# First stage rescheduled over the engines, and the thirteenth projection step taken in two banks

### Which function is being tuned?

```python
x = L0_attn_x                                    # (4, 4096, 1024) f32
xn = _layernorm(x, axis=-1)
s = _L0_attn_ref(xn, Wqkv, bqkv, Wproj, bproj)   # qkv = xn @ Wqkv.T; softmax over the 4 sequences; @ Wproj.T
g = _silu(_L0_ffn_ref(xn, sel_w, sel_b, comp_w, comp_b))
# ffn: 8 selector outputs and 8 component outputs for each of 1024 columns; the component of the largest selector
x = x + s * g
```

### Which lines change?

Tiles 0 to 3 go on as before (scaled on ScalarE, copied by VectorE), but in another order: the root of the next tile stands ahead of the scaling of this one, VectorE does its four copies behind all four statistics, tiles 2 and 3 are turned into banks of a slot instead of `aux`, and the count of warm-up matmuls changes. From tile 4 on GpSimd scales the tile (`scale_tile`, a subtraction and a multiplication by per-partition scalars, f32 to bf16) and ScalarE copies the turned tile out of PSUM (`tile_copy`); VectorE keeps the statistics and the inverse root. GpSimd scales tiles 4 to 15 between the issue of piece 5 and that of piece 6. Pieces 0 to 5 are issued behind input tiles 1 to 6 instead of 2 to 7. The transposes of tiles 4 to 15 stand behind other units. At the end of the q, k and v blocks TensorE waits for each slot by itself instead of for all evictions. Projection step 13 joins the steps that are computed, finished and stored in halves of one bank.

```diff
@@ -53,7 +53,7 @@
     return [(h - 107) // 4] if h >= 107 and (h - 107) % 4 == 0 else []
 
 
-LAST_PARTS = [(14, 0, 512), (14, 512, 512), (15, 0, 512), (15, 512, 256), (15, 768, 256)]
+LAST_PARTS = [(13, 0, 512), (13, 512, 512), (14, 0, 512), (14, 512, 512), (15, 0, 512), (15, 512, 256), (15, 768, 256)]
 
 
 def group_order():
@@ -95,17 +95,20 @@
     return 24 + (c - 2) * 12 + comp * 4 + tb
 
 
+TURNED = {(0, 2): (4, 5), (0, 3): (6,), (0, 4): (7,), (1, 0): (8,), (1, 1): (9,), (1, 3): (10,), (1, 4): (11,),
+          (2, 0): (12,), (2, 1): (13,), (2, 3): (14,), (2, 4): (15,)}
+ROOTS = {(0, 1): (6,), (0, 2): (7,), (0, 3): (8,), (0, 4): (9,), (0, 5): (10,), (1, 0): (11,), (1, 2): (12,),
+         (1, 3): (13,), (1, 5): (14,), (2, 0): (15,)}
+
+
 def turned_behind(tb, i):
 
-    return 4 * tb + 4 + i if i < 4 and tb < 3 else None
-
-
-def scaled_ahead(tb, i):
-
-    t = 4 * tb + {1: 6, 2: 7, 4: 8, 5: 9}.get(i, NT)
-    if tb == 0:
-        t = {0: 5, 2: 6, 3: 7, 4: 8, 5: 9}.get(i, NT)
-    return t if t < NT else None
+    return TURNED.get((tb, i), ())
+
+
+def roots_ahead(tb, i):
+
+    return ROOTS.get((tb, i), ())
 
 
 def build_program():
@@ -175,8 +178,11 @@
 
         return slot("p", 13)[:, 0:n] if at == 768 else slot("p", p)[:, at:at + n]
 
-    def aux_bank(i):
-        return aux[:, (i % 2) * 512:(i % 2) * 512 + 512]
+    def tile_bank(t):
+
+        if t in (2, 3):
+            return qkv_bank(t).bitcast(BF16)
+        return aux[:, (t % 2) * 512:(t % 2) * 512 + 512].bitcast(BF16)
 
     def sem(name):
         return es0.enter_context(nc.semaphore(name))
@@ -193,6 +199,8 @@
     rsq_ok = sem("rsq_ok")
     rs_ok = sem("rs_ok")
     xn_ok = sem("xn_ok")
+    xp_ok = sem("xp_ok")
+    trs_out = sem("trs_out")
     tr_pe = sem("tr_pe")
     tr_out = sem("tr_out")
     w_in = [sem(f"w_in{i}") for i in range(NRING)]
@@ -221,6 +229,13 @@
     out_ok = sem("out_ok")
     o_done = [sem("o_done0"), sem("o_done1")]
 
+    def scaled_wait(e, t):
+
+        if t < 4:
+            e.wait_ge(xn_ok, t + 1)
+        else:
+            e.wait_ge(xp_ok, t - 3)
+
     def rows_of(t):
         return t // 4, slice((t % 4) * 128, (t % 4) * 128 + 128)
 
@@ -228,7 +243,7 @@
         for t in range(NT):
             nn, rows = rows_of(t)
             if t >= NXT:
-                e.wait_ge(xn_ok, t - NXT + 1)
+                scaled_wait(e, t - NXT)
             e.dma_start(out=xt[:, t % NXT, :], in_=x_h[nn, rows, :]).then_inc(x_in[t % NXT], 16)
             if t == 3:
                 e.dma_start(out=bt[:], in_=bt_h).then_inc(bt_in, 16)
@@ -250,16 +265,16 @@
                 e.dma_start(out=abuf[hh * 64:hh * 64 + 64, j % 2, :],
                             in_=aw_h[n // 2, n % 2, 2 * c + hh].rearrange("m b -> (m b)").unsqueeze(0).broadcast_to(
                                 (64, 2048))).then_inc(ab_in[j % 2], 16)
-        for p in range(14):
+        for p in range(13):
             store_rows(e, p)
             if p < 8:
                 load_rows(e, p + 8)
         for i, (p, at, n) in enumerate(LAST_PARTS):
-            e.wait_ge(out_ok, 15 + i)
-            e.dma_start(out=out_h[7, :, (p - 14) * 1024 + at:(p - 14) * 1024 + at + n],
-                        in_=outs[:, p - 14, at:at + n]).then_inc(o_done[p - 14], 16)
+            e.wait_ge(out_ok, 14 + i)
+            e.dma_start(out=out_h[p // 2, :, (p % 2) * 1024 + at:(p % 2) * 1024 + at + n],
+                        in_=outs[:, p % 2, at:at + n]).then_inc(o_done[p % 2], 16)
         e.wait_ge(o_done[0], 16 * 9)
-        e.wait_ge(o_done[1], 16 * 10)
+        e.wait_ge(o_done[1], 16 * 11)
 
     def load_rows(e, p):
         e.dma_start(out=xre[:, p % 8, :],
@@ -282,10 +297,10 @@
                 e.matmul(psum[2][:, 512:1024], ident[:], prod[:, 3, 0:512], start=True, stop=True)
 
         def tile_transposes(t):
-            e.wait_ge(xn_ok, t + 1)
-            if t >= 2:
-                e.wait_ge(tr_out, t - 1)
-            bank = aux_bank(t).bitcast(BF16)
+            scaled_wait(e, t)
+            if t >= 6:
+                e.wait_ge(trs_out, t - 5)
+            bank = tile_bank(t)
             for k in range(KC):
                 tr = e.transpose(bank[:, k * 128:(k + 1) * 128], xnb[:, t % 2, k * 128:(k + 1) * 128], ident[:])
             tr.then_inc(tr_pe, 1)
@@ -317,6 +332,7 @@
         def slot_wait(kind, at):
             g = GROUP_AT[kind, at] - 3
             if g < 0:
+                e.wait_ge(qkv_out, NQKV - 6 + 2 * (g + 3) + 2)
                 return
             kind, at = GROUPS[g]
             if kind == "c":
@@ -342,14 +358,15 @@
             return mm
 
         def last_matmuls():
-            i = PIECE_AT["p", NC - 1]
-            weight_wait(i)
             for p, at, n in LAST_PARTS:
+                i = PIECE_AT["p", p // 2]
+                if p == 14 and at == 0:
+                    weight_wait(i)
                 if at == 768:
                     e.wait_ge(gate_ok, 14)
                 elif at == 0:
                     slot_wait("p", p)
-                ps, tok = last_part(p, at, n), (p - 14) * 1024 + at
+                ps, tok = last_part(p, at, n), (p % 2) * 1024 + at
                 for k in range(KC):
                     mm = e.matmul(ps, weight(i)[:, k, :], attnT[:, k, tok:tok + n],
                                   start=(k == 0), stop=(k == KC - 1))
@@ -357,18 +374,20 @@
 
         e.wait_ge(const_ok, 6)
         e.wait_ge(warm_ok, 1)
-        warm_up(18)
+        warm_up(28)
         for t in range(4):
             tile_transposes(t)
-            warm_up(4 if t < 3 else 6)
+            warm_up((5, 5, 1, 3)[t])
         for tb in range(4):
-            e.wait_ge(tr_out, 4 * tb + 4)
+            if tb == 0:
+                e.wait_ge(tr_out, 4)
+            else:
+                e.wait_ge(trs_out, 4 * tb)
             for i in range(6):
                 if tb == 0:
                     weight_wait(i)
                 qkv_matmuls(i // 3, i % 3, tb)
-                t = turned_behind(tb, i)
-                if t is not None:
+                for t in turned_behind(tb, i):
                     tile_transposes(t)
         for c in range(2, NC):
             for comp in range(3):
@@ -379,7 +398,6 @@
                         chunk_scores(0)
                     if (comp, tb) == (1, 2):
                         chunk_scores(c - 1)
-        e.wait_ge(qkv_out, NQKV)
         for h in range(NH):
             half_matmuls("s", h, xnT).then_inc(s_pe, 1)
             if h == 0:
@@ -388,9 +406,9 @@
             for oc in proj_after(h):
                 if oc == 0:
                     e.wait_ge(av_ok, 32)
-                if oc < NC - 1:
-                    half_matmuls("p", 2 * oc, attnT).then_inc(proj_pe, 1)
-                    half_matmuls("p", 2 * oc + 1, attnT).then_inc(proj_pe, 1)
+                for p in (2 * oc, 2 * oc + 1):
+                    if p < 13:
+                        half_matmuls("p", p, attnT).then_inc(proj_pe, 1)
         last_matmuls()
 
     def scalar_program(e):
@@ -404,6 +422,11 @@
                 e.wait_ge(tr_pe, t - 1)
             e.activation(xnb[:, t % 2, :], xt[:, t % NXT, :], AF.Identity, scale=rstd[:, t:t + 1],
                          bias=nmr[:, t:t + 1]).then_inc(xn_ok, 1)
+
+        def tile_copy(t):
+            e.wait_ge(tr_pe, t + 1)
+            e.activation(xnT[:, :, t * 128:(t + 1) * 128], tile_bank(t).rearrange("p (k b) -> p k b", k=KC),
+                         AF.Identity).then_inc(trs_out, 1)
 
         def qkv_evict(c, comp, tb):
             u = qkv_unit(c, comp, tb)
@@ -441,18 +464,22 @@
         e.wait_ge(const_ok, 6)
         e.activation(std[:, NT:NT + 1], eps_t[:], AF.Sqrt)
         square_root(0)
-        for t in range(5):
+        square_root(1)
+        for t in range(2):
             normalize(t)
-            square_root(t + 1)
+            square_root(t + 2)
+        normalize(2)
+        normalize(3)
+        square_root(4)
+        square_root(5)
         e.wait_ge(bt_in, 16)
         for tb in range(4):
             for i in range(6):
-                t = scaled_ahead(tb, i)
-                if t is not None:
-                    normalize(t)
-                    if t + 1 < NT:
-                        square_root(t + 1)
+                for t in roots_ahead(tb, i):
+                    square_root(t)
                 qkv_evict(i // 3, i % 3, tb)
+                for t in turned_behind(tb, i):
+                    tile_copy(t)
         for c in range(2, NC):
             for comp in range(3):
                 for tb in range(4):
@@ -478,6 +505,8 @@
         def inverse_root(t):
             e.wait_ge(std_ok, t + 1)
             e.reciprocal(rstd[:, t:t + 1], std[:, t:t + 1]).then_inc(rsq_ok, 1)
+            if t >= 4:
+                return
             e.wait_ge(rsq_ok, t + 1)
             e.scalar_tensor_tensor(out=nmr[:, t:t + 1], in0=mv[:, t, 0:1], scalar=-1.0, in1=rstd[:, t:t + 1],
                                    op0=ALU.mult, op1=ALU.mult).then_inc(rs_ok, 1)
```

(49 more changed lines are left out.)

### Where does the old version spend its time?

How to read it: one execution, slowest core, us unless ns; L and a number is a source line. 1 busy time by engine, 2 the same in 40 slices (tenths; PEclk the granted TensorE clock), 3 DMA queues, 4 the chain that set the end, 5 groups by cost and what they waited for, 6 DMA issues and landing times.

```text
span 1152.7 us, 14439 instructions; the slowest of 8 cores (1149.2 to 1152.7 us)
## 1 busy us (share of the span) xinstructions
PE 1127.5 (98%) x5314; PEld 514.8 (45%) x5420; DVE 641.2 (56%) x603; ACT 269.3 (23%) x293; POOL 86.1 (7%) x171
## 2 busy tenths in 40 slices
PE   6899999999999999999999999999999999999998
PEld 3444444444444444444444444444444444444444
DVE  6632212466646673766467457656673655455556
ACT  4643333311131112112211221122112211111111
POOL 1010000000000000000000000000000000000000
PEclk9999999999999999999999999999999999999999
DMA  9482222243333343333333334333342225443512
GB/s 245 124 199 44 39 38 31 39 80 73 55 74 61 58 74 63 70 60 74 55 55 66 63 57 81 55 74 65 55 74 37 37 37 119 101 81 86 101 45 109
DMA packets 36868, 85.17 MB, mean 74 GB/s; under 512 B 5568, under 2 KB 5952, under 8 KB 36800
## 3 DMA queue, kind: packets, MB, share of 16 engines
q0 software_dynamic: 23040, 41.95, 25.2%
q1 hardware_dynamic: 13760, 42.30, 12.5%
HBM read 117.52 MB, written 8.65 MB: 109 GB/s over the span
## 4 chain that ended last, share of the span: by engine, by line
PE 95%; DMA 3%; issue 1%; DVE 1%; ACT 0%; DVEq 0%; ACTq 0%; SPq 0%; POOLq 0%
PE slot L340 80%; PE slot L298 14%; DMA xt<-x 1%; DMA ring<-w 1%; PE aux L308 1%; PE aux L290 0%; DVE abuf L585 0%; DMA out<-abuf 0%; DVE abuf L571 0%; DVE abuf L589 0%; ACT xnb L405 0%; DVE abuf L575 0%; ACT vA L414 0%; DVE bn L473 0%; DVE bn L474 0%
## 5 line engine op out<-in xcount | busy, mean ns | idle before, releaser
L340 PE MATMUL slot<-xnT,ring 128*128 128x512 bf16 x4013 | 880.8, 379 | 5.4 <-ACT vA L414 1.0
L340 PEld LDWEIGHTS slot<-xnT,ring 128*128 128x128 bf16 x4096 | 400.6, 98 | 484.7 <-issue 1.9
L435 ACT ACTIVATE Cb<-slot,bt 128x1024 bf16<-128x1024 f32 x112 | 124.7, 1113 | 661.8 <-PE slot L340 661.8
L535 DVE SCALAR_TENSOR_TENSOR mask<-slot,bt,Mx 128x1024 uint16<-128x1024 f32 x112 | 143.7, 1283 | 165.7 <-PE slot L340 165.7
L548 DVE COPY_PREDICATED Fg<-mask,Cb 128x1024 bf16<-128x1024 uint16 x112 | 137.4, 1227 | 161.6 <-ACT Cb L435 161.6
L298 PE MATMUL slot<-xnT,ring 128*128 128x512 bf16 x750 | 168.8, 381 | 7.5 <-DMA ring<-w 5.9
L643 POOL DMA_DIRECT2D ring<-w x160 | 84.6, 529 | 1006.5 <-PE slot L340 813.3
L538 DVE SCALAR_TENSOR_TENSOR Mx<-slot,bt,Mx 128x1024 f32<-128x1024 f32 x112 | 143.8, 1284 | 12.8 <-DVE mask L535 1.4
L298 PEld LDWEIGHTS slot<-xnT,ring 128*128 128x128 bf16 x768 | 74.2, 98 | 97.1 <-issue 12.4
L496 DVE TENSOR_TENSOR prod<-qk 128x2048 bf16<-128x2048 bf16 x32 | 37.0, 1220 | 106.6 <-ACT qk L414 101.3
L414 ACT ACTIVATE qk<-slot,bt 128x512 bf16<-128x512 f32 x64 | 43.9, 686 | 69.5 <-PE slot L298 69.5
(11 more groups left out here) (39 smaller groups left out, 136.9 us busy)
## 6 DMA issues: line engine op xcount, KB each, us to landing
ring<-w POOLq DMA_DIRECT2D x160, 256.0 KB, 4.1
abuf<-awgt SPq DMA_DIRECT2D x64, 256.0 KB, 5.0
xt<-x SPq DMA_DIRECT2D x16, 512.0 KB, 11.6
xre<-xf SPq DMA_DIRECT2D x16, 512.0 KB, 7.5
out<-abuf SPq DMA_DIRECT2D x14, 512.0 KB, 3.8
out<-abuf SPq DMA_DIRECT2D x3, 256.0 KB, 2.0
awgt<-Aw SPq DMA_DIRECT2D x8, 32.0 KB, 1.9
out<-abuf SPq DMA_DIRECT2D x2, 128.0 KB, 1.9
```

What stands on the lines that cost most here:

```text
L340: mm = e.matmul(ps[:, q * 512:(q + 1) * 512], weight(i)[:, k, :], rows[:, k, tok:tok + 512], start=(k == 0), stop=(k == KC - 1))
L435: e.activation(dst, slot("c", h)[:], AF.Identity, bias=bt[:, col:col + 1]).then_inc(c_out, 1)
L535: e.scalar_tensor_tensor(out=mask[:, n % 2, :], in0=ps[:], scalar=bt[:, col:col + 1], in1=Mx[:, half, :], op0=ALU.add, op1=ALU.is_gt).then ...
```

### How long did it take before?

| | us |
|---|---|
| median of 3 runs | 1155.05 (1153.68 to 1155.29) |
| the profiled execution | 1154.23, span of its slowest core 1152.7 |
| spans of the 8 cores | 1149.2 to 1152.7, granted clock 0.999 to 1.000 of full speed |
| TensorE busy | 1127.5 (98%) |
| VectorE, ScalarE, GpSimd busy | 641.2, 269.3, 86.1 |
| chain that ended last | TensorE 95%, DMA 3%, issue 1%, VectorE 1% |

### Faster or slower?

Change in run time: +0.38%.

The changed kernel took 1159.47 us at the median, the kernel before 1155.17 us: a ratio of 1.0038, with a 95% interval of 1.0027 to 1.005. It is slower by 0.4%, 4.3 us, where faster by 4.3 us was forecast. The profiled execution took 1159.13 us, the span of its slowest core is 1157.4 us and the spans of all cores lie between 1156.5 and 1157.4 us.

The account below looks back on a forecast made before the run. TensorE, busy nearly throughout, was taken as the bound, so only its waits could move the end. The gains 2.3 + 0.6 + 1.0 + 0.4 = 4.3 us gave 1150.7 us, range 1147.8 to 1153.9.

Parts of the forecast that it names:

- the price of GpSimd's instruction: First stage: scaling 1024 elements on GpSimd would take 1.1 us at the memset's rate of 0.53 us for 512.
- The rival: First stage: GpSimd's scaling at 4 us a tile ends near 67 us, total about 1160 us; slower case 0.09.
- The case slower by over 0.2%: Whole kernel: the change makes it slower by over 0.2%, as if GpSimd's scaling is slow; chance 0.09.
- TensorE waiting for each slot by itself ahead of the selector steps: Before the selector steps: TensorE's wait for the last eviction goes, 1.0 us.
- a shorter tail: Tail: halving projection step 13 lets VectorE's last parts start some 0.4 us sooner.
- The sixth weight piece, piece 5: First stage: issued behind input tile 6, piece 5 lands sooner, 2.3 us taken, with a floor of about 1.5 us.
- Half of the low clock: First stage, 38 to 44 us: of 1.3 us lost to TensorE's lowered clock, 0.6 us comes back.
- ScalarE's trade of a scaling for a copy: First stage: ScalarE swaps a scaling for a copy of like size, off the path, no gain counted.
- the two terms of the first stage: First stage: piece 5 sooner, 2.3 us, and half of the low clock back, 0.6 us.

Follow-up runs that it names:

- the parts outside the first stage alone: Kernel before with only the selector steps waiting for each slot by itself and projection step 13 done in two banks: 1153.57 us, ratio 0.9988.

### Why was the prediction wrong?

**The cause.** The kernel became 4.3 us slower because GpSimd needs 3.78 us to scale one tile of 128x1024, and does twelve in a row, 45.4 us between 21.3 and 66.8 us; with the scaling on VectorE, in the same order, TensorE turns the last of them at 59.4 us. TensorE waits 7.9 us for tiles that GpSimd scales; in the kernel before it waited for scaled tiles only for the first four. With only the scaling moved to VectorE, where it takes 0.81 us a tile, the changed kernel took 1150.66 us, 0.34% less than before instead of 0.38% more. With only GpSimd's scaling put into the kernel before, that took 1163.6 us, 0.77% more. With half of the columns on GpSimd (2.2 us a tile) the changed kernel took 1151.2 us.

**The step that failed** is the price of GpSimd's instruction. The forecast's sum has no term for the scaling on GpSimd. No row of the kernel before had this arithmetic on GpSimd; the prediction took the rate of a memset (512 elements in 0.53 us, so 1.1 us for 1024). The measured 3.78 us is 3.4 times that. The rival had been written down almost as it came: at 4 us a tile the twelve would end near 67 us and the time be about 1160 us; measured were 66.8 us and 1159.47 us. The case slower by over 0.2% was given a chance of 0.09, with nothing but the memset as a price. What was left out is a limit: the prediction's own start near 19 us and need near 59 us leave twelve tiles 40 us, an estimate of 3.3 us a tile; with the start and the end that the traces later showed, 21.3 and 59.4 us, it is 3.2 us. Above that, by this estimate, TensorE waits. The time of a write of constants does not say on which side of that limit an instruction falls that reads f32, does two operations with scalars per partition and converts.

The Trainium skill warns of it: GPSIMD Engine Reference, section 4.1, sends elementwise work to VectorE, as GpSimd is about 2 times slower with two inputs and "roughly line-rate" with one. The traces agree with the direction, not with the figures: with one input tensor GpSimd took 3782 ns where VectorE took 814 ns, 4.6 times as much. From the figure of the Trainium skill, GPSIMD Engine Reference, section 3.1, 4497 ns for a two-input addition of 2048 elements, one tile would be estimated at 2.2 us, which would have kept up; the measurement decides.

**The rest of the sum held, in part by luck.** The forecast of 1150.7 us is what the change takes when VectorE does the scaling, 1150.66 us. By its terms:

- TensorE waiting for each slot by itself ahead of the selector steps was to give 1.0 us, and a shorter tail 0.4 us. These parts alone in the kernel before gave 0.12%, 1.4 us (0.3 to 2.3); TensorE's wait of 1.0 us is gone, and the tail is 0.5 us shorter. Right. In the one profile of the changed kernel the tail was not shorter, and six of its eight cores waited there for stores. Why the stores took longer stays open (on the slowest core 5.0 us median for 512 KB, 3.8 us before), since those of the kernel with these parts alone took 5.2 us and its tail was shorter.
- The sixth weight piece, piece 5, was to come 2.3 us sooner, and 1.5 us at the least, because it is issued behind input tile 6 instead of 7 and tile 6 had arrived by 18.3 us. Mis-sized: with the scaling on VectorE its unit starts at 35.57 us on the slowest core, before at 36.32 us, 0.75 us sooner (over the cores at 34.7 to 35.7 us against 34.6 to 36.7 us). What failed is the assumption that tile 6 would keep its time. With the pieces issued earlier it comes later, so that piece 5 is issued at 21.66 us, before at 21.87 us; over the eight cores at a mean of 20.9 us against 21.8 us. The DMA engines are full in both orders (a share of 1.02 to 1.04 over 20 to 32 us), so a likely reason is that the earlier pieces take their share from the input; no run separates this.
- Half of the low clock was to come back, 0.6 us. On the slowest core it was more: before, it ran at 0.93 and 0.78 of full speed over 32 to 38 and 38 to 44 us, which is 1.7 us (0.07 and 0.22 of 6 us each), behind the wait of 2.03 us for piece 5; with the scaling on VectorE no core's clock falls in that stretch. But only that one of the eight cores of the profile had a low clock there. Another waited 2.21 us at the same place and kept 1.00, so the wait alone does not bring it.

Together the two terms of the first stage were forecast at 2.9 us. At the first score matmuls the last of the cores (75.6 us) leads the last of before (77.9 us) by 2.3 us, but the mean of the cores leads by only 0.6 us (75.2 against 75.8 us), each in one execution. The medians, 1150.66 us against 1153.57 us with the parts outside the first stage alone, leave 2.9 us for the first stage if the parts add up, which was not run. How this divides between the weights and the clock stays open.

**ScalarE's trade of a scaling for a copy** was rightly held to be off the path: the copy takes 1.02 us, the scaling took 1.24 us, and with the scaling on VectorE TensorE never waits for ScalarE behind tile 3.

### What carries over to other kernels?

Before work is moved to an idle engine, work out the most that one instruction may take there before it sets the pace: from its first possible start to the consumer's need of the last, divided by the count. If no row shows that operation on that engine, the price is open, and the chance given to the slow case has to reflect that; the rate of a memset is no stand-in for arithmetic. One engine's free time in a stage counts by the longest instruction it would have to fit in a row, not by its share of the span (7% for GpSimd before). A transfer that is issued behind another's arrival does not keep its old times once the issues move: before counting on an earlier release, ask what else then shares the engines (here the arrival that was to release piece 5 at 18.3 us came at 21.7 us).

### What did the hardware show that was not expected?

- GpSimd's subtraction and multiplication by per-partition scalars, f32 to bf16, took 3768 to 3785 ns for 128x1024 in two kernels, on all eight cores, whether VectorE was taking statistics (up to 56 us) or idle (from then on). The same on VectorE took 811 to 814 ns, and ScalarE's scaled identity 1240 ns.
- 512 columns took GpSimd 2062 to 2343 ns with VectorE scaling the other half at the same time, more than half of 3782 ns, and one of VectorE's twelve took 984 ns instead of 547 ns. Whether that is the two engines meeting or a fixed cost of the instruction was not taken apart.
- The first stage's end differs between the cores of the kernel before by 3.4 us (first score matmuls at 74.6 to 77.9 us), with 1.7 us of low clock on the last of them; with GpSimd setting the pace it differs by 0.7 us (82.5 to 83.2 us). The loss is 5.2 us on the slowest core and about 7 us on the mean of the cores.
